# An LSTM decoder: the full-precision state computed on GpSimd, its high part on VectorE

## The diff under test

In the decoder the product that gives the full state moves from VectorE to GpSimd; VectorE still makes `h_hi` and `h_lo`. GpSimd waits for the same two semaphores as VectorE, and the wait for a free half of `recent` moves to it with the write. Its copy to `hist` becomes a part of its step. `dve_low` waits for `hi_ready` too, after `full_done`. In the encoder VectorE still makes both, and there the second wait in `dve_low` is the only difference.

```diff
-    def dve_state(self, dve, t, full=None):
-        full = self.h_full[:, :] if full is None else full
+    def dve_state(self, dve, t, full):
         dve.wait_ge(self.tanh_done, t + 2)
         dve.wait_ge(self.scaled_done, t + 2)
         dve.tensor_tensor(self.h_hi[:, :], self.out_scaled[:, :], self.tanh_c[:, :], ALU.mult)\
            .then_inc(self.hi_ready, 1)
-        dve.tensor_tensor(full, self.out_scaled[:, :], self.tanh_c[:, :], ALU.mult).then_inc(self.full_done, 1)
+        if full is not None:
+            dve.tensor_tensor(full, self.out_scaled[:, :], self.tanh_c[:, :], ALU.mult).then_inc(self.full_done, 1)
+
+    def pool_full(self, pool, t, full):
+        pool.wait_ge(self.tanh_done, t + 2)
+        pool.wait_ge(self.scaled_done, t + 2)
+        pool.tensor_tensor(full, self.out_scaled[:, :], self.tanh_c[:, :], ALU.mult).then_inc(self.full_done, 1)
 
     def dve_low(self, dve, t, full=None):
         full = self.h_full[:, :] if full is None else full
         dve.wait_ge(self.full_done, t + 2)
+        dve.wait_ge(self.hi_ready, t + 2)
         dve.tensor_tensor(self.h_lo[:, :], full, self.h_hi[:, :], ALU.subtract).then_inc(self.lo_ready, 1)
...
     @block.vector                                  # decoder
         def step(t, k, j):
             s.dve_prods(dve, t)
             s.dve_cell(dve, t)
             s.dve_out(dve, t)
-            if k % GROUP == 0:
-                dve.wait_ge(kept, j * (BODY // GROUP) + k // GROUP + 1)
-            s.dve_state(dve, t, full(t, k))
+            s.dve_state(dve, t, None)
             s.dve_low(dve, t, full(t, k))
...
     @block.gpsimd                                  # decoder
-        def keep(j, group, n):
-            first = j * BODY + group * GROUP
-            pool.wait_ge(s.full_done, first + n + 1)
-            pool.tensor_copy(hist[:, :, bass.ds(first, n)], recent[:, group % 2, :, 0:n]).then_inc(kept, 1)
-        with pool.Fori(0, LOOPS) as j:
-            for group in range(BODY // GROUP):
-                keep(j, group, GROUP)
...
+        s.pool_full(pool, -1, recent[:, 1, :, GROUP - 1])
+        def step(t, k, j):
+            if k % GROUP == 0:
+                pool.wait_ge(kept, j * (BODY // GROUP) + k // GROUP + 1)
+            s.pool_full(pool, t, full(t, k))
+            last = k % GROUP + 1
+            if last == GROUP or (k == TAIL - 1 and isinstance(j, int)):
+                pool.wait_ge(s.full_done, t + 2)
+                pool.tensor_copy(hist[:, :, bass.ds(t + 1 - last, last)], recent[:, k // GROUP % 2, :, 0:last])\
+                    .then_inc(kept, 1)
+        time_loop(pool, step)
```

More of the change, by code:

```diff
@@ L792, in _ @@
             s.clear(dve)
-        fwd.dve_state(dve, -1)
+        fwd.dve_state(dve, -1, fwd.h_full[:, :])
         fwd.dve_low(dve, -1)
         def step(t, k, j):
-            bwd.dve_state(dve, t - 1)
+            bwd.dve_state(dve, t - 1, bwd.h_full[:, :])
             fwd.dve_prods(dve, t)
@@ L802, in step @@
             fwd.dve_out(dve, t)
-            fwd.dve_state(dve, t)
+            fwd.dve_state(dve, t, fwd.h_full[:, :])
             bwd.dve_prods(dve, t)
@@ L809, in _ @@
         time_loop(dve, step)
-        bwd.dve_state(dve, T - 1)
+        bwd.dve_state(dve, T - 1, bwd.h_full[:, :])
         for s in streams:
@@ L899, in _ @@
         s.clear(dve)
-        s.dve_state(dve, -1, recent[:, 1, :, GROUP - 1])
+        s.dve_state(dve, -1, None)
         s.dve_low(dve, -1, recent[:, 1, :, GROUP - 1])
@@ L917, in _ @@
             pool.memset(hist[:, 2 * half:2 * half + 2, T:], 0.0).then_inc(kept, 1)
-        def keep(j, group, n):
-            first = j * BODY + group * GROUP
-            pool.wait_ge(s.full_done, first + n + 1)
-            pool.tensor_copy(hist[:, :, bass.ds(first, n)], recent[:, group % 2, :, 0:n]).then_inc(kept, 1)
-        with pool.Fori(0, LOOPS) as j:
-            for group in range(BODY // GROUP):
-                keep(j, group, GROUP)
-        for group in range(-(-TAIL // GROUP)):
-            keep(LOOPS, group, min(GROUP, TAIL - group * GROUP))
+        s.pool_full(pool, -1, recent[:, 1, :, GROUP - 1])
[9 more added lines that the diff above has]
+        time_loop(pool, step)
 E = 64
```

## What the kernel has to compute

```python
def step(carry, xw):
    h, c = carry
    z = xw + h @ U
    i, f, g, o = jnp.split(z, 4, axis=-1)
    i, f, g, o = sigmoid(i), sigmoid(f), tanh(g), sigmoid(o)
    c = f * c + i * g
    h = o * jnp.tanh(c)
    return (h, c), h
# encoder: one pass forward, one backward, the last states joined
dec = _lstm(rep @ Wd + bd, Ud, return_sequences=True)   # x is the same at every step
return dec @ Wo + bo
```

## The kernel as it stood

| | us |
|---|---|
| time, median of 3 runs (lowest to highest) | 4886.68 (4883.82 to 4892.62) |
| span of the profiled execution | 4890.1 |
| of it the decoder's loop, from the first to the last `h_lo_dec` | 2334.7 to 4115.7 |
| PE busy in the span | 3017.6 (62%) |
| DVE busy in the span | 2693.1 (55%) |
| ACT busy in the span | 1687.7 (35%) |
| POOL busy in the span | 311.5 (6%) |

### Profiler output for the unedited kernel

The page is one execution under the profiler, slowest core; times in us unless marked ns, Lnnn a source line. Parts: engine busy times, 40 slices in busy tenths (PEclk is TensorE's granted clock), DMA queues, the critical chain, the costliest instruction groups (busy, mean ns, idle before and its releaser), DMA issues. The chain is left out here.

```text
span 4890.1 us, 178432 instructions
## 1 busy us (share of the span) xinstructions
PE 3017.6 (62%) x65506; PEld 2460.1 (50%) x65507; DVE 2693.1 (55%) x20738; ACT 1687.7 (35%) x10194; POOL 311.5 (6%) x662
## 2 busy tenths in 40 slices
PE   7968888888888877888444444444434444348286
PEld 3357777777777767777333333333333333337132
DVE  1266666666666666667444445444454544611287
ACT  1054444444444444445222222222222222001043
POOL 5000000000000000000000000000000000153400
PEclk8755555555555555555555555555555555555576
DMA  2010000000000000000200000000000000023000
GB/s 64 0 77 4 4 4 4 4 4 4 4 4 4 5 4 4 4 4 4 36 0 0 0 0 0 0 0 0 0 0 0 0 0 1 7 58 68 16 0 11
DMA packets 78610, 50.00 MB, mean 10 GB/s; under 512 B 64929, under 2 KB 72161, under 8 KB 76897
## 3 DMA queue, kind: packets, MB, share of 16 engines
q1 hardware_dynamic: 55361, 31.38, 2.4%
q10 hardware_dynamic: 17952, 4.46, 0.4%
q0 software_dynamic: 4608, 4.73, 0.4%
HBM read 23.60 MB, written 16.95 MB: 8 GB/s over the span
## 5 line engine op out<-in xcount | busy, mean ns | idle before, releaser
L460 PE MATMUL z_ifg_dec<-h_hi_dec,U 128*128 128x4 f16 x9909 | 440.3, 168 | 1063.6 <-DVE h_hi_dec L511 1063.6
L460 PEld LDWEIGHTS z_ifg_dec<-h_hi_dec,U 128*128 128x128 bf16 (+1 forms) x9909 | 349.1, 105 | 1170.1 <-DVE h_hi_dec L511 1170.1
L460 PE MATMUL z_ifg_fwd<-h_hi_fwd,U 128*128 128x4 f16 x9909 | 444.9, 168 | 311.4 <-issue 211.6
L460 PEld LDWEIGHTS z_ifg_fwd<-h_hi_fwd,U 128*128 128x128 bf16 (+1 forms) x9909 | 352.4, 105 | 392.6 <-issue 216.9
L493 DVE SCALAR_TENSOR_TENSOR prods_dec<-gates_dec 128x8 f32<-128x8 f32 x1101 | 183.9, 167 | 604.6 <-ACT gates_dec L481 604.6
L481 ACT ACTIVATE gates_dec<-z_ifg_dec 128x12 f32<-128x12 f32 x1101 | 200.4, 182 | 883.1 <-PE z_ifg_dec L460 883.1
L460 PE MATMUL z_ifg_bwd<-h_hi_bwd,U 128*128 128x4 f16 x9909 | 439.9, 168 | 58.0 <-DVE h_hi_bwd L511 8.3
L460 PEld LDWEIGHTS z_ifg_bwd<-h_hi_bwd,U 128*128 128x128 bf16 (+1 forms) x9909 | 350.4, 105 | 141.1 <-DVE h_hi_bwd L511 112.6
L486 ACT ACTIVATE tanh_c_bwd<-gates_bwd 128x4 f32<-128x4 f32 x1101 | 225.8, 205 | 404.1 <-DVE gates_bwd L498 404.1
L486 ACT ACTIVATE tanh_c_fwd<-gates_fwd 128x4 f32<-128x4 f32 x1101 | 226.1, 205 | 399.6 <-DVE gates_fwd L498 399.6
L486 ACT ACTIVATE tanh_c_dec<-gates_dec 128x4 f32<-128x4 f32 x1101 | 225.8, 205 | 392.6 <-DVE gates_dec L498 392.6
(11 more groups left out here) (350 smaller groups left out, 9154.6 us busy)
## 6 DMA issues: line engine op xcount, KB each, us to landing
raw<-slots SPq DMA_DIRECT2D x68, 128.0 KB, 2.3
slots<-zeros SPq DMA_DIRECT2D x8, 1024.0 KB, 9.7
answers<-res ACTq DMA_DIRECT2D x34, 128.0 KB, 2.2
gamma<-in_L_tok_d_gamma_batched SPq DMA_DIRECT2D x8, 512.0 KB, 7.9
expert_w<-in_L_ffn_W SPq DMA_DIRECT2D x1, 2048.0 KB
slots<-XN,slot POOLq DMA_INDIRECT x72, 2.1
got<-answers,slot POOLq DMA_INDIRECT x72, 2.4
out_h<-R SPq DMA_DIRECT2D x4, 256.0 KB
```

The costliest lines, as they stand in the source:

```text
L460: return pe.matmul(out, U[part][:, g * H:(g + 1) * H], h[:, :], start=False, stop=last, skip_group_check=True)
```

## Expected

The prediction took the latency of the decoder's chain of 1,101 steps as the bound: the low part 0.05 us later a step adds 55 us, nothing for the encoder, so 4887 becomes 4942 us, 8 times in 10 between 4878 and 5030.

## On the chip

Change in run time: +0.64%.

The changed kernel took 4917.31 us (median of 4 runs, 4911.73 to 4926.27) against 4888.55 us of the kernel before in 4 runs: a ratio of 1.0064, with a 95% interval of 1.0049 to 1.0078. It is 29 us slower. In a second series it took 4914.67 us against 4888.42 us, a ratio of 1.0054 (1.0037 to 1.0071). The profiled execution of the changed kernel is its slowest of the four, 4926.27 us, so the profiles differ by more than the medians.

What follows compares the result with a forecast made beforehand.

Steps and rivals of the forecast that it cites:

- the handover to GpSimd: Decoder: passing the state through GpSimd starts the low part 0.05 us later; times 1,101 steps, 55 us.
- the low part of the state ends last before the next gates: Decoder: TensorE waits for the low part, so its delay should lengthen the step one for one.
- GpSimd's start: Decoder: GpSimd starts the product 0.09 us after tanh, taken from its copies' 0.06 and 0.17 us.
- its product, foretold at 0.19: Decoder: GpSimd's product of few columns takes 0.19 us, as its smallest copy does.
- The state was foretold: Decoder: full state from GpSimd ready at 3001.18, with tanh ending at 3000.90; VectorE's was ready at 3001.17.
- 0.02 for the second wait: Decoder: the second wait ahead of the low part should cost some 0.02 us a step.
- The release: Decoder: passing the state from GpSimd on to VectorE should cost 0.05 us, as from VectorE to TensorE.
- the encoder's second wait: Encoder: met before the first wait, since the high part is made first on the same queue; counted as nothing.

## Afterwards

### Why the direction was right and the mechanism only in part

The main cause of the measured loss is the second wait ahead of the encoder's low parts, and not the handover to GpSimd. With this wait left out of the encoder, the changed kernel was only 9.6 us slower than before, a ratio of 1.0019 (1.0009 to 1.0028); with it, 26 to 29 us slower in two series. So the wait brings 17 to 19 us, in two ways. (1) The encoder's own loop took 2054.5 us on average in the four profiled runs that had the wait and 2044.7 in the six that had not, 10 us; added alone to the kernel before, it cost 13 us. (2) In the decoder, VectorE issues the low part 90 and 120 ns late at two fixed places of the loop's body, 68 times, some 7 us; these late low parts are gone when the encoder's wait is left out. (3) What remains is the state's longer way over GpSimd: without the encoder's wait the decoder's loop took 1793.9 us instead of 1781.0, 13 us, and the encoder's in that run was 3 us shorter than before.

- That the low part of the state ends last before the next gates, so that its delay lengthens the step one for one: right. When GpSimd made its product twice, the low part came 150 ns later and the step grew by 149 ns.
- GpSimd's start, foretold 0.09 us after tanh, and its product, foretold at 0.19: 0.078 and 0.203 us. The state was foretold 0.28 us after tanh's end and came after 0.281; VectorE itself had it after 0.270. This term was right.
- The step that failed in the decoder is the handover. 0.05 us were foretold to pass the state to VectorE and 0.02 for the second wait. Measured were 0.033 us for both; the second wait is met while VectorE waits for the first and adds nothing to a common step. The low part so came 10 ns later, not 50, and the handover cost some 11 us, not 55. The release was taken from another pair of engines, VectorE to TensorE (0.05), though the trace before had nearer cases: VectorE started 0.032 us after ScalarE's tanh. For the 0.02 of the second wait no row stood at all.
- That the encoder's second wait costs nothing because it is met already: wrong by 10 us. It is met, and no single step waits for it, but it is a record more on VectorE's queue for each low part. After the change the line of that wait has 3,305 records, one for nearly every low part of the three streams:

```profile
L525 DVEq EVENT_SEMAPHORE  x3305: 21/21/21, 281.9 to 4148.1; - x195
```

  The median encoder step is 1618 ns before and after, so the 10 us come at a few places of the body of 32 steps. Without the step that holds the jump, a body takes 51.69 to 51.74 us in the six profiled runs without the wait and 51.95 to 51.99 in the four with it: some 0.25 us, 34 times, 8 to 9 us. One of these places, VectorE in the encoder after, with the full state 0.31 us behind `h_hi` instead of 0.08 and nothing awaited:

```profile
1142.20 0.16 DVE L510 TENSOR_TENSOR h_hi_bwd<-out_scaled_bwd,tanh_c_bwd 128x4 f16<-128x4 f32 x1 [0.19 <-ACT tanh_c_bwd L486]
1142.51 0.16 DVE L513 TENSOR_TENSOR h_full_bwd<-out_scaled_bwd,tanh_c_bwd 128x4 f32<-128x4 f32 x1
```

  Counted in the records, these places lie exactly 128 queue entries apart: the 178th, 306th and 434th entry of the body of 547 after, the 179th, 307th and 435th of the body of 483 before. What one costs differs with the operation that stands there. Before, the 12th, 21st and 29th step of the body are longer by 0.09, 0.23 and 0.26 us; after, the 3rd, 11th and 18th by 0.27, 0.20 and 0.23. That is 0.12 us more in a body, about half of the 0.25; where the other half comes from stays open.
- The late low parts in the decoder weren't thought of. They have the same spacing: 16 steps of 8 entries, 128. With one more VectorE operation in a step they moved, to the 127th and the 255th entry, again 128 apart. From the late entry at the end of the encoder's body to the late one in the decoder's there are 385 or 386 entries in three programs and 641 in a fourth, so 3 or 5 times 128 and one or two more, even where 91 waits ahead of the loop, which became 44 entries, had moved the code. So the place is set by the count of entries in VectorE's program: the encoder's second waits, some 91 entries more ahead of the decoder's loop, moved the late place onto the low part. Without them it falls on VectorE's scaled output gate, and no operation is late. That the spacing is that of the instruction supply is argued: in two of the encoder's bodies each late entry was followed within a microsecond by a packet on the queue that loads instructions, but in the decoder that queue moved a single packet between 2400 and 4140 us. What VectorE does at such an entry stays open.

So 4942 us was foretold and about 4917 measured. That this lies so near is partly luck: one term was five times too large, 55 us for 11, and two others, of 10 to 13 and of 7 us, were missing and made up a part of it. Open is also the handover's cost to a few us: the same decoder code of the kernel before took 1781.0 us in one program and 1786.5 in another, and the changed kernel's 1804.4 and 1798.4 in two executions; the means of VectorE's single operations differ by 1 to 3 ns between profiled runs.

### What to carry to other kernels

A hop over another engine on a chain of short operations is to be summed from end to end (wake, operation, release), and the release from the nearest case in the trace; here the hop itself was only 10 ns in 1,600. Count queue entries as well as operations, and count them in the trace: a wait that is always met still lengthens the engine's code and shifts all that follows. Here that cost more than the handover that was foretold to decide. If a change alters code that another stage shares, look at that stage's stretch too.

### What the runs showed of the hardware

- VectorE's decoder loop of 299 queue entries a body was fetched anew at each jump, 2.25 us each time; with 259 to 291 this was not seen. The encoder's loop of 483 or 547 entries keeps the instruction queue busy in every kernel (191 packets in 1900 us).
- VectorE started late at entries 128 apart, in the encoder by 0.18 to 0.28 us, in the decoder by 0.03 to 0.35 us, or not at all where it had to wait anyway.
- Of two waits ahead of an operation the one written last became a queue record of its own; where that one came last in time, the operation started 70 ns later (0.62 instead of 0.55 us idle). Where the wait that came last was the one written first, nothing was lost (the low part 33 ns after GpSimd's end). Written 91 times in a row, met waits became 44 records.
- GpSimd's product of 128x4 took 203 ns, VectorE's 157; GpSimd started it 78 ns after ScalarE's end, VectorE its own 32 ns after. A second product on GpSimd started 151 ns after the first.
- VectorE's product slowed from 157 to 176 ns beside GpSimd's on the same operands, in the run where both made it.
